# A gated recurrence and a mixture of experts on one core: ScalarE normalises the first two row tiles of the next group ahead of the current group's exponentials

## The chip, the cores and the metric

The kernel runs on one core of one Trainium2 chip. The metric is the device time of one execution in microseconds (us); several executions are summarised by their median. The engines are called by their short names: PE is TensorE (matmuls; PEld is its weight load), ACT is ScalarE, DVE is VectorE, POOL is GpSimd, SP is SyncE.

## The reference

Input x has 4 x 2048 tokens of 256 numbers. Every token is layer-normalised (xn), and two branches start from xn:

```
xn = (x - mean) / sqrt(var + 1e-5)
combined = xn @ W_in + b_in                       # 256 embed + 8 state inputs
gate = sigmoid(combined @ W_g + b_g)
state[t] = gate[t]*state[t-1] + (1-gate[t])*state_in[t]     # 2048 steps per sequence
s = concat(embed, states) @ W_out + b_out
scores = softmax(xn @ wg.T)                       # 32 experts in 8 groups of 4
# keep the 4 best groups, of these the 4 best experts; at most 1280 tokens for an expert
y = sum over the chosen experts of weight * (silu(xn@w1) * (xn@w3)) @ w2
z = (silu(xn@sw1) * (xn@sw3)) @ sw2               # shared expert, every token
out = x + s * silu(y + z)
```

## The kernel before, in words

The 8192 tokens form 64 tiles of 128 rows, 32 pairs of two tiles (p = 0 to 31) and 16 groups of four tiles (g = p // 2). The kernel has two stages. In the first one (some 30 to 460 us of the trace) every pair is normalised, transposed and split into a high and a low part, goes through the shared expert and the gate projection, and the router chooses four experts for each token; POOL then scatters the normalised rows into `slot_rows` in HBM, sorted by expert. In the second stage PE runs the experts' matmuls over these rows, and POOL adds the results into `y_sum`. A short tail forms the output. The change lies in the first stage alone.

Each engine has its own program in a fixed order, and engines wait for each other by semaphores. In the first stage all of them loop over the pairs; i is 0 for the first pair of a group and 1 for the second.

- **ACT** (loop over `p` in the scalar block, the order that the change edits): `xhigh(p+1)` (L1179) copies the transposed rows to the high part; `take_s` (L1157); `silu(p)` (L1185); `take_logits_t`, `gates`, `take_logits` (L1164, L1209 to L1213, L1172) of pair p+1; for i = 0 `exps(g)` (L1149, the exponentials of the group's 4 x 32 scores, with an activation table load ahead) and in groups 0, 2, 6 and 10 `norm_sd` (L1104, a square root, with a table load of its own); `states_high(p+1)` (L1219, L1220); `normalise` of two tiles of group g+1 (L1115, two instructions); `take_z(p-1)` (L1200); `act_high(p)` (L1191).
- **normalise** writes `rows[slot]`, which is one of four buffers. It waits for the scale and shift of the group (`norm_ready`), for groups 4 and later for the scatters of the group that had the buffer before (`scattered`), and for group 1 for 18 stores with which SP fills `slot_rows` from the same buffer (`prefilled`, L458).
- **DVE** (loop over `p`): `xlow(p+1)` (L1425, the low part), for i = 0 `route_centre` (L1476, L1477), `recurrence(p+1)` (L1440, L1448), `gate_act(p)` (L1431), `states_low(p+1)` (L1453), `route_groups` and `route_experts` (L1484 to L1508), `act_low(p)` (L1435), in some groups `statistics` (L1346); for i = 1 the rest of the routing (L1516 to L1555) comes first.
- **PE** (loop over `p`): `transpose_tokens(p+1)` (L860, waits for the normalised rows), `add_states(p)` (L935, waits for `states_high` and `states_low`), the first half of `up(p)` (L876 to L878, makes `h1`), then `gate_inputs(p+1)` (L956 to L958, waits for `xhigh` and `xlow`), `down(p-1)` (L894 to L896), `logit_transposes(p+1)` (L965), for i = 1 `positions`, the second half of `up(p)`, and `s_inputs(p+1)` (L925 to L927).
- **POOL** issues 16 scatters for each group (L766), spaced by `hold`, which waits for a semaphore: two of these waits are for `take_logits`, others for `act_high`, `act_low` and the end of `up`.
- **SP** fills `slot_rows` with zero rows ahead of the first scatter, stores z and loads what the second stage needs.

The two places that matter most for the change, as they stand in the kernel:

```
def normalise(g, tiles):
    slot = g % SLOTS
    sc.wait_ge(norm_ready, norm_chunk(g) + 1)
    if g >= SLOTS:
        sc.wait_ge(scattered[slot], g // SLOTS * SCATTERS + 16)
    elif g == 1:
        sc.wait_ge(prefilled, 16 * PREFILLS)
```

Of the kernel before, what the change touches and what calls it, by code (L numbers as in the profile page):

```python
# [21 lines left out]
GROUPS = N // GN  # L22
# [42 lines left out]
def build(nc, x, w_in, b_in, w_g, b_g, w_out, b_out, wg, w1, w2, w3, sw1, sw2, sw3, out):  # L65
    ctx = ExitStack()
    with ctx:
# [247 lines left out]
        def first_raw(n):  # L315
            return s_all[:, TILES - 6 + 2 * n:TILES - 4 + 2 * n, :]
# [26 lines left out]
        def norm_chunk(g):  # L343

            return next(n for n, groups in enumerate(NORM_CHUNKS) if g in groups)
# [5 lines left out]
        def norm_column(g):  # L351
            return g % SLOTS * GT

        def region(i):

            return slice(i * PAIR, i * PAIR + PAIR)
# [727 lines left out]
        def _(sc):  # L1084
# [16 lines left out]
            def norm_sd(chunk):  # L1101
                sc.wait_ge(var_ready, chunk + 1)
                cols = norm_cols(chunk)
                av(sd[:, cols], sd[:, cols], ACT.Sqrt).then_inc(sd_ready, 1)  # L1104
# [8 lines that stand above are left out]
                for t in tiles:  # L1113
                    c = norm_column(g) + t
                    av(rows[slot][:, t, 0:D], x_all[:, g * GT + t, :], ACT.Identity, bias=shift[:, c:c + 1],  # L1115
                       scale=rstd[:, c:c + 1]).then_inc(xn_ready, 1)
# [30 lines left out]
            def exps(g):  # L1147
                sc.wait_ge(centred, g + 1)
                av(ex[:, :, :], ex[:, :, :], ACT.Exp).then_inc(exp_ready, 1)  # L1149

            def take_s(p):

                if p == A_PAIRS - 3:
                    sc.wait_ge(wl_ready, 6)
                for t in range(2):
                    sc.wait_ge(ls_ready, 2 * p + t + 1)
                    av(s_all[:, 2 * p + t, :], ls[t][:, 0:D], ACT.Copy).then_inc(ls_taken, 1)  # L1157

            def take_logits_t(p):

                sc.wait_ge(gb_ready, p + 1)
                if p > 0:
                    sc.wait_ge(lg_ready, p)
                av(logits_t[:, :], gb[LOGIT_ROW:GATE_COLS, 0:PAIR], ACT.Copy).then_inc(lt_ready, 1)  # L1164

            def take_logits(p):

                g, i = divmod(p, 2)
                sc.wait_ge(lg_ready, p + 1)
                if g > 0:  # L1170
                    sc.wait_ge(centred, g)
                av(logits[:, 2 * i:2 * i + 2, :], xt[:, 0:2 * E].rearrange("p (t e) -> p t e", t=2), ACT.Copy  # L1172
                   ).then_inc(lg_taken, 1)

            def xhigh(p, cols, wait=None):
                sc.wait_ge(xt_ready, p + 1)
                if wait is not None:
                    sc.wait_ge(*wait)
                av(xh[:, :, cols], xt[:, :].rearrange("p (k t) -> p k t", k=KD), ACT.Copy).then_inc(xh_ready, 1)  # L1179

            def silu(p):
                sc.wait_ge(h1_ready, p + 1)
                if not is_zero(p):
                    sc.wait_ge(actl_ready, 2 * p)
                av(act[:, :], h1[:, :], ACT.Silu).then_inc(silu_ready, 1)  # L1185

            def act_high(p):
                sc.wait_ge(act_ready, p + 1)
                if not is_zero(p):
                    sc.wait_ge(down_ready, p)  # L1190
                av(acth[:, :], act[:, :], ACT.Copy).then_inc(acth_ready, 2)  # L1191

            def take_z(p):
                sc.wait_ge(down_ready, p + 1)
                if p == A_PAIRS - 1:
                    av(last_z.rearrange("p t c -> p (t c)"), yb[:, :], ACT.Copy).then_inc(z_ready, 2)
                    return
                if not is_zero(p):
                    sc.wait_ge(z_stored, 16 * p)
                av(yw[:, :, :].rearrange("p t c -> p (t c)"), yb[:, :], ACT.Copy).then_inc(z_ready, 2)  # L1200

            def gates(p):

                sc.wait_ge(gb_ready, p + 1)
                if is_zero(p):
                    sc.wait_ge(wl_ready, 3)
                else:
                    sc.wait_ge(states_ready, p)
                av(gate, gb[0:SD, 0:PAIR], ACT.Tanh, bias=gate_bias[:, :], scale=0.5).then_inc(tanh_ready, 1)  # L1209
                sc.wait_ge(tanh_ready, p + 1)  # L1210
                av(omg, gate, ACT.Copy, bias=0.5, scale=-0.5).then_inc(omg_ready, 1)
                sc.wait_ge(omg_ready, p + 1)
                av(gate, gate, ACT.Copy, bias=0.5, scale=0.5).then_inc(gate_ready, 1)  # L1213

            def states_high(p, i):
                sc.wait_ge(states_ready, p + 1)
                if not is_zero(p - 1):
                    sc.wait_ge(ls_ready, 2 * p - 2)
                av(state_hl[0:SD, region(i)], states[:, region(i)], ACT.Copy).then_inc(state_high, 1)  # L1219
                av(state_hl[64:64 + SD, region(i)], states[:, region(i)], ACT.Copy).then_inc(state_high2, 1)  # L1220
# [10 lines left out]
            for p in range(A_PAIRS):  # L1231
                g, i = divmod(p, 2)
                has_next = p < A_PAIRS - 1
                if has_next:
                    xhigh(p + 1, region(1 - i), (h3_ready, p) if p > 0 else None)
                take_s(p)
                silu(p)
                if has_next:
                    take_logits_t(p + 1)
                    gates(p + 1)  # L1240
                    take_logits(p + 1)
                if i == 0:
                    exps(g)
                    if g in (0, 2, 6, 10):
                        norm_sd(norm_chunk(g + 2))
                if has_next:
                    states_high(p + 1, 1 - i)
                if g < GROUPS - 1:
                    normalise(g + 1, range(2 * i, 2 * i + 2))
                if p > 0:  # L1250
                    take_z(p - 1)
                act_high(p)
                if p in FIRST_SPLITS:
                    n = FIRST_SPLITS.index(p)
                    sc.wait_ge(first_loaded, 48)
                    av(w_hl[0][:, 2 * n, :, :], first_raw(n), ACT.Copy).then_inc(wh_ready, 1)
# [543 lines left out]
```

## Time and profile before

| what | before |
|---|---|
| median of 3 executions | 1218.88 us (1212.69 to 1219.15) |
| profiled execution, its own time | 1217.78 us |
| its span | 1216.0 us |
| PE busy in the span | 1009.5 us (83%) |
| DVE, POOL, ACT busy | 794.2, 727.6, 587.8 us |
| mean granted PE clock | 0.917 |

The span runs from the first to the last instruction of the profiled execution; its own time is 1.8 us longer. In the profile's lines, L12 is line 12 of the kernel, "out<-in" are the names of the tiles, and the part in square brackets is the idle time of the engine just ahead of the instruction with what ended it. "remote" there, and "another core or an unknown queue" in the chain of waits, mean that the profile finds no instruction that ended at the moment when the awaited semaphore changed.

### The profile page before, as it was taken

The page shows a single profiled execution, that of the slowest core. Times are in us where ns is not written, and L with a number is a line of the kernel's source. Part 1 is how long each engine was busy: PE and PEld are TensorE (multiplying, and loading weights), DVE is VectorE, ACT ScalarE, POOL GpSimd, SP SyncE. Part 2 cuts the span into 40 slices and gives each one's busy share as a digit, 9 for nine tenths or more (in the row PEclk, how much of TensorE's full clock was granted, in tenths as well). Part 3 has the DMA queues.
Part 4 walks back from the last instruction along what each step waited for, and adds up shares of the span by engine and source line. Part 5 has one row for each costly group of instructions (what it writes and reads, how often), then busy time and mean ns, then how long its engine had stood idle before and what let it go on. Part 6 is the DMA issues. An engine that isn't in the chain of part 4 may idle for free.

```text
span 1216.0 us, 29759 instructions
## 1 busy us (share of the span) xinstructions
PE 1009.5 (83%) x7995; PEld 982.6 (81%) x7995; DVE 794.2 (65%) x2558; ACT 587.8 (48%) x1116; POOL 727.6 (60%) x572
## 2 busy tenths in 40 slices
PE   6776777787675766889999999999999999999910
PEld 4776676676675765889999999999999999999910
DVE  5666656665563643666766677777777777776767
ACT  4656656555665641344444444444444444444432
POOL 1155555566564663647766666666666666666554
PEclk9888888888888886999999999999999999999955
DMA  9922332233232335789978788879887888887788
GB/s 274 282 101 106 115 109 102 102 119 108 104 114 96 111 128 153 148 160 184 173 165 163 144 184 189 173 161 194 174 197 151 178 167 179 169 172 154 155 224 300
DMA packets 173493, 194.11 MB, mean 160 GB/s; under 512 B 19785, under 2 KB 165234, under 8 KB 173426
## 3 DMA queue, kind: packets, MB, share of 16 engines
q1 hardware_dynamic: 119488, 121.81, 34.2%
q0 software_dynamic: 53312, 71.50, 31.3%
q8 instruction: 30, 0.49, 0.2%
q14 instruction: 37, 0.30, 0.1%
q10 hardware_dynamic: 626, 0.01, 0.0%
HBM read 91.10 MB, written 105.79 MB: 162 GB/s over the span
## 4 chain that ended last, share of the span: by engine, by line
PE 64%; another core or an unknown queue 10%; DVE 7%; ACT 6%; issue 6%; DMA 3%; SPq 2%; DVEq 0%; ACTq 0%; POOL 0%; POOLq 0%
PE h L876 12%; PE h L878 12%; PE h L877 12%; PE xt L860 6%; PE yb L896 6%; PE yb L894 6%; PE yb L895 6%; DVE s_all L1774 2%; DVE s_all L1771 2%; DMA slot_rows<-rows 1%; ACT rows L1115 1%; DVE act L1431 1%; DMA y_sum<-y_more,y_idx 1%; PE ls L935 1%
## 5 line engine op out<-in xcount | busy, mean ns | idle before, releaser
L876 PE MATMUL h<-xh,w_hl 128*128 (+1 forms) x1392 | 420.6, 302 | 14.1 <-DVE xl L1425 13.0
L730 POOL DMA_INDIRECT y_sum<-y_more,y_idx x208 | 330.4, 1589 | 161.3 <-DVE y_more L1702 104.9
L878 PE MATMUL h<-xl,w_hl 128*128 (+1 forms) x1392 | 404.6, 291 | 0.0
L877 PE MATMUL h<-xh,w_hl 128*128 (+1 forms) x1392 | 403.0, 290 | 0.0
L766 POOL DMA_INDIRECT slot_rows<-rows,dest_idx x256 | 255.4, 998 | 201.7 <-ACT logits L1172 81.6
L876 PEld LDWEIGHTS h<-xh,w_hl 128*128 128x128 f32 x1392 | 275.1, 198 | 16.5 <-issue 15.4
L877 PEld LDWEIGHTS h<-xh,w_hl 128*128 128x128 f32 x1392 | 275.5, 198 | 0.0
L878 PEld LDWEIGHTS h<-xl,w_hl 128*128 128x128 f32 x1392 | 275.0, 198 | 0.0
L1191 ACT ACTIVATE acth<-act 128x512 fp32r<-128x512 f32 x174 | 109.8, 631 | 324.1 <-PE yb L896 288.2
L1435 DVE TENSOR_TENSOR actl<-act,acth 128x512 fp32r<-128x512 f32 x174 | 120.4, 692 | 182.7 <-ACT acth L1191 144.6
L894 PE MATMUL yb<-w_hl,acth 128*128 128x256 f32 x696 | 199.6, 287 | 12.5 <-DVE y_more L1702 8.6
L896 PE MATMUL yb<-w_hl,actl 128*128 128x256 f32 x696 | 199.3, 286 | 0.0
L895 PE MATMUL yb<-w_hl,acth 128*128 128x256 f32 x696 | 199.2, 286 | 0.0
L1185 ACT ACTIVATE act<-h 128x512 f32<-128x512 f32 x174 | 104.2, 599 | 136.1 <-remote 59.3
L860 PE MATMUL xt<-ident,rows 128*128 128x128 f32 x660 | 104.6, 283 | 56.3 <-ACT rows L1115 52.7
L1425 DVE TENSOR_TENSOR xl<-xt,xh 128x512 f32 (+1 forms) x174 | 119.2, 685 | 44.8 <-ACT xh L1179 40.4
L894 PEld LDWEIGHTS yb<-w_hl,acth 128*128 128x128 f32 x696 | 135.4, 195 | 13.3 <-issue 13.3
L895 PEld LDWEIGHTS yb<-w_hl,acth 128*128 128x128 f32 x696 | 134.8, 194 | 0.0
L896 PEld LDWEIGHTS yb<-w_hl,actl 128*128 128x128 f32 x696 | 134.8, 194 | 0.0
L860 PEld LDWEIGHTS xt<-ident,rows 128*128 128x128 f32 x660 | 78.7, 146 | 60.7 <-ACT rows L1115 55.9
L730 POOL DMA_INDIRECT y_sum<-yw,y_idx x60 | 95.8, 1597 | 53.2 <-DVE yw L1702 32.9
L1431 DVE TENSOR_TENSOR act<-act,h 128x512 f32<-128x512 f32 x174 | 117.8, 677 | 10.8 <-remote 9.0
(232 smaller groups left out, 1462.9 us busy)
## 6 DMA issues: line engine op xcount, KB each, us to landing
rows<-slot_rows SPq DMA_DIRECT2D x133, 289.0 KB
raw<-L_ffn_w SPq DMA_DIRECT2D x100, 256.0 KB
slot_rows<-rows SPq DMA_DIRECT2D x47, 289.0 KB, 9.7
x_all<-L_attn_x SPq DMA_DIRECT2D x16, 512.0 KB, 7.1
out<-s_all SPq DMA_DIRECT2D x32, 256.0 KB, 4.7
y_sum<-yw SPq DMA_DIRECT2D x31, 256.0 KB
slot_rows<-rows,dest_idx POOLq DMA_INDIRECT x256
y_sum<-y_more,y_idx POOLq DMA_INDIRECT x208
```

The lines of the kernel that those rows point to most:

```text
L730: pool.indirect_dma_start(y_dram, bass.IndirectOffsetOnAxis(y_index(buf, t), 0), y_out[buf][:, t, :], None, bounds_check=token_bound, oob_ ...
L766: pool.indirect_dma_start(slot_rows, bass.IndirectOffsetOnAxis(dest_idx[slot][:, t, k:k + 1], 0), rows[slot][:, t, :], None, bounds_check= ...
L860: last = nc.tensor.transpose(xt[:, k * PAIR + t * P:k * PAIR + t * P + P], rows_t[:, t, k * P:k * P + P], ident[:, :])
L876: mm(out, high, xh[:, k, cols], start=(k == 0), stop=False)
L877: mm(out, low, xh[:, k, cols], start=False, stop=False)
L878: ins = mm(out, high, xl[:, k, cols], start=False, stop=(k == KD - 1))
L894: mm(dst, acth[:, c:c + P], wts[:, 4, k, :], start=(k == 0), stop=False)
L895: mm(dst, acth[:, c:c + P], wts[:, 5, k, :], start=False, stop=False)
L896: ins = mm(dst, actl[:, c:c + P], wts[:, 4, k, :], start=False, stop=(k == KD - 1))
L1425: v.tensor_tensor(xl[:, :, cols], xt[:, :].rearrange("p (k t) -> p k t", k=KD), xh[:, :, cols].bitcast(F32), ALU.subtract).then_inc(xl_rea ...
L1431: v.tensor_tensor(act[:, :], act[:, :], h3[:, :], ALU.mult).then_inc(act_ready, 1)
L1435: v.tensor_tensor(actl[:, :], act[:, :], acth[:, :].bitcast(F32), ALU.subtract).then_inc(actl_ready, 2)
```

## The change

For i = 0, the two instructions of `normalise(g + 1, range(2))` move ahead of `exps(g)`, `norm_sd` and `states_high(p + 1)`. For i = 1 nothing moves. Nothing is added or removed, and no other engine's program changes.

```
--- before.py
+++ after.py
@@ -1240,13 +1240,15 @@
                     gates(p + 1)
                     take_logits(p + 1)
                 if i == 0:
+                    if g < GROUPS - 1:
+                        normalise(g + 1, range(2))
                     exps(g)
                     if g in (0, 2, 6, 10):
                         norm_sd(norm_chunk(g + 2))
                 if has_next:
                     states_high(p + 1, 1 - i)
-                if g < GROUPS - 1:
-                    normalise(g + 1, range(2 * i, 2 * i + 2))
+                if i == 1 and g < GROUPS - 1:
+                    normalise(g + 1, range(2, 4))
                 if p > 0:
                     take_z(p - 1)
                 act_high(p)
```

ACT's program in group 0, first pair, from `take_logits(1)` on, before (in brackets the semaphores that an instruction waits for):

```order
L1172 ACTIVATE logits<-xt 128x64 [waits lg_ready]
L1149 ACT_TABLE_LOAD
L1149 ACTIVATE ex<-ex 128x128 [waits centred]
L1104 ACT_TABLE_LOAD
L1104 ACTIVATE sd<-sd 128x8 [waits var_ready]
L1219 ACTIVATE state_hl<-raw 8x256 [waits states_ready]
L1220 ACTIVATE state_hl<-raw 8x256
L1115 ACTIVATE rows<-x_all,shift,rstd 128x256 [waits prefilled,norm_ready]
L1115 ACTIVATE rows<-x_all,shift,rstd 128x256
L1191 ACTIVATE acth<-act 128x512 [waits act_ready]
```

The same place with the change:

```order
L1172 ACTIVATE logits<-xt 128x64 [waits lg_ready]
L1115 ACTIVATE rows<-x_all,shift,rstd 128x256 [waits prefilled,norm_ready]
L1115 ACTIVATE rows<-x_all,shift,rstd 128x256
L1149 ACT_TABLE_LOAD
L1149 ACTIVATE ex<-ex 128x128 [waits centred]
L1104 ACT_TABLE_LOAD
L1104 ACTIVATE sd<-sd 128x8 [waits var_ready]
L1219 ACTIVATE state_hl<-raw 8x256 [waits states_ready]
L1220 ACTIVATE state_hl<-raw 8x256
L1191 ACTIVATE acth<-act 128x512 [waits act_ready]
```

The two rows of L1115 stand ahead of both table loads, the exponentials, the square root and the copies of the states, and their wait for `prefilled` stands there with them.

ACT's program in group 3, first pair, before:

```order
L1172 ACTIVATE logits<-xt 128x64 [waits centred,lg_ready]
L1149 ACT_TABLE_LOAD
L1149 ACTIVATE ex<-ex 128x128 [waits centred]
L1219 ACTIVATE state_hl<-raw 8x256 [waits ls_ready,states_ready]
L1220 ACTIVATE state_hl<-raw 8x256
L1115 ACTIVATE rows<-x_all,shift,rstd 128x256 [waits scattered0,norm_ready]
L1115 ACTIVATE rows<-x_all,shift,rstd 128x256
L1200 ACTIVATE yw<-yb 128x512 [waits z_stored,down_ready]
```

The same place with the change:

```order
L1172 ACTIVATE logits<-xt 128x64 [waits centred,lg_ready]
L1115 ACTIVATE rows<-x_all,shift,rstd 128x256 [waits scattered0,norm_ready]
L1115 ACTIVATE rows<-x_all,shift,rstd 128x256
L1149 ACT_TABLE_LOAD
L1149 ACTIVATE ex<-ex 128x128 [waits centred]
L1219 ACTIVATE state_hl<-raw 8x256 [waits ls_ready,states_ready]
L1220 ACTIVATE state_hl<-raw 8x256
L1200 ACTIVATE yw<-yb 128x512 [waits z_stored,down_ready]
```

The same two rows pass one table load, the exponentials and the two copies of the states; what follows from L1200 on keeps its place.

## Rows read from the trace of the kernel before

**Rows 1.** Waits, 30 to 520 us: engine, line <- releaser: us in total, times, longest

```profile
ACT act L1185 <- remote: 59.3, 14, 9.6
...
PE xt L860 <- ACT rows L1115: 52.7, 16, 5.9
...
DVE act L1431 <- remote: 9.0, 3, 3.5
```

**Rows 2.** Timeline of ACT in group 0: start us, us, instruction [idle before <-releaser]

```profile
35.67 1.28 ACT L1149 ACT_TABLE_LOAD   x1
36.97 0.31 ACT L1149 ACTIVATE ex<-ex 128x128 f32<-128x128 f32 x1
...
38.71 0.40 ACT L1219 ACTIVATE state_hl<-raw 8x256 fp32r<-8x256 f32 x1
...
40.98 1.09 ACT L1115 ACTIVATE rows<-x_all,shift,rstd 128x256 f32<-128x256 f32 x2 [1.43 <-DMA slot_rows<-rows]
41.98 0.61 ACT L1191 ACTIVATE acth<-act 128x512 fp32r<-128x512 f32 x1
...
46.26 0.60 ACT L1185 ACTIVATE act<-h 128x512 f32<-128x512 f32 x1 [0.54 <-PE h L878]
```

**Rows 3.** Timeline of DVE in group 0

```profile
39.14 0.41 DVE L1453 TENSOR_TENSOR state_hl<-raw,state_hl 8x256 fp32r<-8x256 f32 x1 [0.76 <-ACT state_hl L1219]
...
41.41 0.29 DVE L1508 TENSOR_TENSOR masked<-ex,g_keep 128x128 f32<-128x128 f32 x1
42.69 0.69 DVE L1435 TENSOR_TENSOR actl<-act,acth 128x512 fp32r<-128x512 f32 x1 [0.99 <-ACT acth L1191]
...
45.03 0.66 DVE L1425 TENSOR_TENSOR xl<-xt,xh 128x512 fp32r<-128x512 f32 x1
```

**Rows 4.** Timeline of PE in group 0

```profile
42.12 1.11 PE L860 MATMUL xt<-ident,rows 128*128 128x128 f32 x4 [4.55 <-ACT rows L1115]
42.89 0.78 PE L935 MATMUL ls<-wo,state_hl 128*128 128x256 f32 x2
...
46.02 0.41 PE L956 MATMUL gb<-xh,wgh 128*96 128x256 f32 x1
```

**Rows 5.** Timeline of ACT in group 3

```profile
116.79 1.28 ACT L1149 ACT_TABLE_LOAD   x1
...
118.83 0.42 ACT L1219 ACTIVATE state_hl<-raw 8x256 fp32r<-8x256 f32 x1 [0.43 <-DVE raw L1448]
...
119.71 1.09 ACT L1115 ACTIVATE rows<-x_all,shift,rstd 128x256 f32<-128x256 f32 x2
...
129.00 0.60 ACT L1185 ACTIVATE act<-h 128x512 f32<-128x512 f32 x1 [4.86 <-remote]
```

**Rows 6.** Timeline of all engines in group 3

```profile
117.59 0.97 POOL L766 DMA_INDIRECT slot_rows<-rows,dest_idx  x1 [4.19 <-ACT logits L1172]
...
119.55 0.41 DVE L1453 TENSOR_TENSOR state_hl<-raw,state_hl 8x256 fp32r<-8x256 f32 x1
...
120.86 0.66 PE L860 MATMUL xt<-ident,rows 128*128 128x128 f32 x4 [0.70 <-ACT rows L1115]
...
123.43 0.33 PE L956 MATMUL gb<-xh,wgh 128*96 128x256 f32 x1 [0.24 <-issue]
...
126.51 0.97 POOL L766 DMA_INDIRECT slot_rows<-rows,dest_idx  x1 [0.30 <-issue]
```

**Rows 7.** Timeline of all engines at the end of group 6

```profile
206.66 0.97 POOL L766 DMA_INDIRECT slot_rows<-rows,dest_idx  x1 [1.22 <-issue]
...
210.49 0.97 POOL L766 DMA_INDIRECT slot_rows<-rows,dest_idx  x1 [0.30 <-issue]
...
212.44 0.22 ACT L1172 ACTIVATE logits<-xt 128x64 f32<-128x64 f32 x1 [1.24 <-remote]
```

**Rows 8.** Timeline of all engines in group 12

```profile
361.14 0.66 PE L860 MATMUL xt<-ident,rows 128*128 128x128 f32 x4 [1.32 <-ACT rows L1115]
...
372.70 0.60 ACT L1179 ACTIVATE xh<-xt 128x512 fp32r<-128x512 f32 x1 [10.61 <-remote]
```

More of the change, by code:

```diff
@@ L1242, in _ @@
                 if i == 0:
+                    if g < GROUPS - 1:
+                        normalise(g + 1, range(2))
                     exps(g)
@@ L1247, in _ @@
                     states_high(p + 1, 1 - i)
-                if g < GROUPS - 1:
-                    normalise(g + 1, range(2 * i, 2 * i + 2))
+                if i == 1 and g < GROUPS - 1:
+                    normalise(g + 1, range(2, 4))
                 if p > 0:
```

## The prediction

> **What bounds the kernel now.** I read the waits first, then the timelines of one group after another, and last the chain of waits of each. The waits show what the change is after: PE stands 16 times, once a group, for rows that ACT normalises, 52.7 us in all [rows 1]. A second entry there is larger: the SiLU of L1185 waits 59.3 us for a "remote" releaser [rows 1]. Whether the first entry is worth anything depends on the second, so I followed one plain group through.
>
> In group 3 ACT has taken the logits at 116.8 us, loads the table, computes the exponentials, waits 0.43 us for the recurrence, copies the states and normalises from 119.71 on [rows 5]. PE transposes at 120.86 after 0.70 us of idling; the matmuls that the SiLU of the next pair needs are over when PE goes on with L956 at 123.43 [rows 6]. Yet the SiLU starts at 129.00, after 4.86 us of idling [rows 5]. What ended just before is a run of eight scatters on POOL, from 117.59 to 126.51 + 0.97 = 127.48 [rows 6]. The reader is to see that the run starts right after the logits were taken, which is ahead of everything that the change moves, and that the SiLU comes 1.5 us after the run's end. I found the same in seven groups (1, 3, 4, 5, 7, 9 and 11), with 0.7 to 1.5 us each time. PE's news of finished work seems to reach the others only when the run is over. In these groups the clock of the group is POOL's run, not the normalisation.
>
> The other groups have their own ties to POOL. In 2, 6 and 10 the next logits come about 1 us after a second run of four: in group 6 it starts at 206.66, its last scatter ends at 211.46, and L1172 starts at 212.44 with a remote wait [rows 7]. In 8, 13 and 14 the multiply of L1431 waits for a remote releaser, 9.0 us in three waits [rows 1], and DVE comes to the low part of the states (L1453), which PE needs, only behind it. In group 12 the transposes are over at 361.80, and ACT hears of it at 372.70 [rows 8].
>
> Group 0 is different. POOL has nothing to scatter yet, so its engines time each other directly. And there the normalisation stands 1.43 us for a DMA: 18 stores that fill the slots from the same buffer, which end just before 40.98 us [rows 2].
>
> **The change part by part.**
>
> *Group 0: the wait moves ahead of other work.* The stores do not end earlier because ACT asks earlier. So the normalisation still starts at 40.98 and ends at 42.07 [rows 2]. But the table load of the exponentials, which started at 35.67, now stands behind it and starts at 42.08: 6.4 us later. Behind it in the same order come the exponentials, the second table load, the square root and the copies of the states, which start at 38.71 + 6.4 = 45.1 instead of 38.71 [rows 2].
>
> Who waits for these: DVE's L1453 for the states, started at 39.14 [rows 3], now at 45.1 + 0.4 = 45.5, done at 46.0. PE then adds the states at 46.0 instead of 42.89 [rows 4], 3.1 us late. On DVE the routing and L1435 and L1425 are queued behind L1453. From L1453's start to that of L1508 it took 41.41 - 39.14 = 2.27 us; L1508 takes 0.29; L1435 can follow at 48.1, since L1191 (0.61 us [rows 2]), right behind the copies, is over by 46.6; from L1435's start to L1425's start it was 45.03 - 42.69 = 2.34 us (the statistics between), and L1425 takes 0.66 [rows 3]. That is 48.1 + 2.34 + 0.66 = 51.1 us. PE's gate matmuls (L956) need this low part; they started at 46.02, right behind the up matmuls [rows 4], and will start at 51.1: 5.1 us late. The SiLU at 46.26 [rows 2] waits for the up matmuls alone, is 3.1 us late and not last. Everything that ends group 0 (logits, gates, placing, the first scatter) follows from the gate matmuls, so the first scatter comes 5.1 us later, and with it all POOL runs of later groups.
>
> Bounds: 3.1 us, if only PE's own path counted, and 6.4 us, the whole shift of the exponentials. I take 5.1, by the DVE rows.
>
> Here a rule speaks against the change. The first switch of tables took 36.97 - 35.67 = 1.30 us from load to exponential [rows 2]. The Trainium skill, page ScalarE: Activation LUTs, section "What ACT_TABLE_LOAD costs", adds a drain of some 1.38 us to every load of 1.28. By it two switches behind the wait would cost 2.8 us more, 7.9 in place of 5.1, as an estimate from that page. The row shows no such drain, so I stay with the row.
>
> *Plain groups: PE's wait shrinks, but by little.* With the normalisation first, the two rows are ready 119.71 - 116.79 = 2.9 us earlier. PE's next step after the transposes is to add the states, and these now come later: the normalisation takes 1.09, and the table load and exponentials 118.83 - 0.43 - 116.79 = 1.6 [rows 5], so the copy starts at 119.5 instead of 118.83, L1453 at 119.9 instead of 119.55 [rows 6], and PE can add the states at 120.4. Before, that was behind the transposes, at 120.86 + 0.41 = 121.3. So at most 0.9 us of the 2.9 is left, and DVE runs 0.4 us late. In the seven groups of the long run the SiLU waits for POOL in any case: 0. In 8, 13 and 14 DVE's L1453 is tied to the remote wait: 0. Group 12: 0, see the rivals.
>
> *Groups 2, 6 and 10* have the square root as well, so ACT has no waiting to save there: the sum of its work up to L1191 is the same, and POOL's second run, which waits for L1191, starts when it did: 0.
>
> *What moves besides.* The two instructions issue no DMA. Their wait for earlier scatters moves ahead too, by some 3 to 4 us; in the trace of before none of the normalisations waited for a scatter, and the buffer is four groups old, so I cost it at nothing. If that cover were gone, the exponentials would be late by as much as the scatter.
>
> *Sum.* 1217.78 (the profiled execution's own time) + 5.1 = 1222.9 us. The profiled execution is 1.1 us below the median of the three runs, so against the median the same step would read 1224.0.
>
> **The rivals.**
>
> *Faster: PE's wait is the bound.* If the remote waits are only slack and each group follows the transposes, the eleven plain groups give 0.9 us each and the three with a square root 0.4 each, since there the copies and transposes are further apart: 11.1 us. 1222.9 - 11.1 = 1211.8 us. For it: the 52.7 us [rows 1]. Against it: the SiLU that stays behind for 4.86 us after PE is done [rows 5, 6]. The Trainium skill, page Perfetto Trace Analysis, section "Optimization Strategy", would have one find the gaps of the busiest engine and make what they wait for start sooner. That is this rival, whose price is the 11.1 us above; the trace agrees that PE has the gaps, not that they set the time.
>
> *Faster: group 12 alone.* Its 10.61 us wait begins with transposes done only at 361.80 [rows 8]. They would be done 1.3 us earlier. If their news then comes before the hold begins, the pair's gate matmuls and down matmuls run inside the hold, and up to 4 us are saved: 1218.9 us. For it: in group 3 L956 heard of the low part 5.8 us into a run with only 0.24 us of waiting [rows 6]. Against it: the matmuls that PE had ended by then in the same run were not heard of before 129.00 [rows 5].
>
> *Slower: DVE falls behind in every group.* The states copy later delays L1453 and the whole routing behind it, 0.4 us in eleven plain groups and 1.09 us in the three with a square root, where nothing was waited for: 4.4 + 3.3 = 7.7 us. 1222.9 + 7.7 = 1230.6 us. It decides where the low part (L1425) reaches PE's gate matmuls last: in group 3 PE waited 0.24 us there already [rows 6]. Against it: in the groups with a long run, what the gate matmuls made is heard of only after the run.
>
> **How the numbers follow.** Forecast 0.57, PE bound 0.12, group 12 0.14, DVE behind 0.17. The likeliest is 1222.9 us, with 1220.9 to 1224.2 as its own range from the bounds 3.1 and 6.4. For 8 in 10 I take 1212 to 1229: both faster rivals, and the slower one if a good half of the groups fall behind. A measurement of this kernel can tell about 0.5% (6.1 us) from no change. The slower rival (0.17) and about a fifth of the forecast, at its upper end with some scatter, are slower by more than that: 0.28. Faster by more is the first rival, part of which stays inside, with scatter: 0.10. Within: 0.62.
>
> **What would show it.** Right: the normalisation of group 0 still starts near 41 us behind its DMA; the exponentials of group 0 start near 43.4 instead of 36.97; the first scatter is about 5 us later; in groups 3, 4 and 5 the distance from the logits to the SiLU (in group 3, 116.8 to 129.00 us [rows 5]) stays as it is; PE's total wait on L1115 falls from 52.7 us, and a new wait on L1453 takes much of its place. Wrong: the distance from the logits of one group to those of the next shrinks in the plain groups (first rival) or grows (the slower one), or the first scatter comes at its old time.

## The result

The changed kernel takes 1226.52 us (median of 38 executions, 1211.27 to 1233.91) beside 1219.0 us of the kernel before on the same chip (38 executions, 1203.13 to 1233.01). The ratio is 1.0057 with a 95% interval of 1.0033 to 1.0080, so the change costs 6.9 us (4.0 to 9.8). The ratio compares means and leaves out executions in the slower state (over 1.5% above the fastest of their kernel), so it is not the quotient of the two medians, which are 7.5 us apart. The forecast was 1222.9 us, 5.1 us more than the profiled execution before. The point value lies just past the 0.5% that I had set as the bound of "no change". The profiled execution of the changed kernel took 1221.78 us (span 1220.0 us, mean granted PE clock 0.909); it is one of the shorter ones, 4.7 us below its median.

In the changed kernel all lines behind line 1244 have numbers that are two higher: L1453 is now L1455, L1435 is L1437, L1425 is L1427, L1431 is L1433.

Group 0, timeline of ACT after the change (start us, us, instruction, in brackets the idle time before it):

```profile
40.77 1.09 ACT L1115 ACTIVATE rows<-x_all,shift,rstd 128x256 f32<-128x256 f32 x2 [7.30 <-DMA slot_rows<-rows]
41.88 1.28 ACT L1149 ACT_TABLE_LOAD   x1
43.17 0.31 ACT L1149 ACTIVATE ex<-ex 128x128 f32<-128x128 f32 x1
...
44.91 0.40 ACT L1219 ACTIVATE state_hl<-raw 8x256 fp32r<-8x256 f32 x1
...
48.59 1.28 ACT L1185 ACT_TABLE_LOAD   x1 [1.16 <-DVE actl L1437]
49.88 0.60 ACT L1185 ACTIVATE act<-h 128x512 f32<-128x512 f32 x1
```

The same stretch, timeline of DVE:

```profile
45.34 0.41 DVE L1455 TENSOR_TENSOR state_hl<-raw,state_hl 8x256 fp32r<-8x256 f32 x1 [9.16 <-ACT state_hl L1219]
...
47.82 0.69 DVE L1437 TENSOR_TENSOR actl<-act,acth 128x512 fp32r<-128x512 f32 x1
...
50.16 0.66 DVE L1427 TENSOR_TENSOR xl<-xt,xh 128x512 fp32r<-128x512 f32 x1
```

And PE:

```profile
41.91 1.12 PE L860 MATMUL xt<-ident,rows 128*128 128x128 f32 x4 [4.70 <-ACT rows L1115]
...
45.90 0.76 PE L935 MATMUL ls<-wo,state_hl 128*128 128x256 f32 x2 [2.87 <-DVE state_hl L1455]
...
50.91 0.33 PE L956 MATMUL gb<-xh,wgh 128*96 128x256 f32 x1 [1.69 <-issue]
```

ACT stands 7.30 us for the stores instead of 1.43 [rows 2]. The exponentials start at 43.17 instead of 36.97, the states at 44.91 instead of 38.71 [rows 2], L1455 at 45.34 instead of 39.14 [rows 3], and PE reaches the gate matmuls at 50.91 instead of 46.02 [rows 4]: 4.89 us late where 5.1 was forecast. POOL's first scatter comes at 57.80 us; before it came at 53.39, so 4.41 us are left. The other 0.48 us come back on PE: the 18 matmuls from L956 on take 2.28 us up to L965 (50.91 to 53.19) where they took 2.76 before (46.02 to 48.78). The granted clock was 1.00 (2.4 GHz) from 50.9 to 53.2 us here, after PE had worked from 45.90 on with a pause of 1.69 us; before, it was 0.50 (1.2 GHz) from 46.0 to 47.2 us, where PE had worked since 42.12, after 4.55 us of idling.

In these two profiles the 4.41 us do not simply travel to the end. The last scatter comes 1.8 us later (499.22 us; before 497.41), and the rest of the execution takes 2.2 us longer (720.8 us; before 718.6). That the loss stems from group 0 rests on the runs below, not on this pair of traces.

The waits of the first stage (30 to 520 us) after the change:

```profile
ACT act L1185 <- remote: 35.2, 11, 6.4
PE ls L935 <- DVE state_hl L1455: 34.2, 11, 6.0
...
ACT logits_t L1164 <- remote: 18.9, 8, 3.7
...
PE xt L860 <- ACT rows L1115: 12.2, 8, 4.7
```

PE's wait for the rows falls from 52.7 us [rows 1] to 12.2, and a wait of 34.2 us for the states takes its place. The remote wait of the SiLU falls from 59.3 us [rows 1] to 35.2, and a remote wait of the next step, the copy of the gate matmuls' result (L1164), grows from 5.7 us to 18.9. Group 4 shows how, on ACT and POOL:

```profile
148.49 0.22 ACT L1172 ACTIVATE logits<-xt 128x64 f32<-128x64 f32 x1 [2.58 <-remote]
...
156.62 0.60 ACT L1185 ACTIVATE act<-h 128x512 f32<-128x512 f32 x1 [0.43 <-PE h L878]
...
158.52 0.97 POOL L766 DMA_INDIRECT slot_rows<-rows,dest_idx  x1 [0.30 <-issue]
...
160.87 0.38 ACT L1164 ACTIVATE logits_t<-gb 32x256 f32<-32x256 f32 x1 [3.66 <-remote]
```

PE's gate matmuls of this pair, at the same place:

```profile
156.27 0.28 PE L958 MATMUL gb<-xl,wgh 128*96 128x256 f32 x1
```

The SiLU now starts 7.9 us after the logits' end; before, it started 12.1 us after it in this group. But the gate matmuls end at 156.55 us and ACT takes their result only at 160.87, 1.4 us after the run of eight scatters (158.52 + 0.97 = 159.49). Of the 4.2 us that ACT gains at the SiLU it gives most back one instruction later: from these logits to the next it takes 14.05 us, 0.5 us less than before (14.59).

### The profile page after: what moved, and what is told of

Read it like the earlier page. It is cut to its first block, busy times and chain, and to the rows that moved or that the text cites. A ratio compares the mean times of both kernels' runs of the same rounds, so it can differ in the third digit from the quotient of the medians.

```text
span 1220.0 us, 29759 instructions
## 1 busy us (share of the span) xinstructions
PE 1007.5 (83%) x7995; PEld 979.1 (80%) x7995; DVE 793.3 (65%) x2558; ACT 586.3 (48%) x1116; POOL 728.6 (60%) x572
## 3 DMA queue, kind: packets, MB, share of 16 engines
q1 hardware_dynamic: 119488, 121.81, 34.2%
## 4 chain that ended last, share of the span: by engine, by line
PE 66%; another core or an unknown queue 10%; DVE 8%; issue 5%; ACT 5%; DMA 3%; SPq 2%; DVEq 0%; ACTq 0%; POOL 0%; POOLq 0%
PE h L878 12%; PE h L876 12%; PE h L877 12%; PE yb L894 6%; PE yb L896 6%; PE yb L895 6%; PE xt L860 5%; DVE s_all L1776 2%; DVE s_all L1773 2%; DMA slot_rows<-rows 1%; PE gb L958 1%; PE ls L935 1%; DMA y_sum<-y_more,y_idx 1%; DVE act L1433 1%
## 5 line engine op out<-in xcount | busy, mean ns | idle before, releaser
L1437 DVE TENSOR_TENSOR actl<-act,acth 128x512 fp32r<-128x512 f32 x174 | 120.4, 692 | 181.5 <-ACT acth L1191 140.0
L1427 DVE TENSOR_TENSOR xl<-xt,xh 128x512 f32 (+1 forms) x174 | 119.2, 685 | 47.7 <-ACT xh L1179 40.1
L894 PEld LDWEIGHTS yb<-w_hl,acth 128*128 128x128 f32 x696 | 137.0, 197 | 16.4 <-issue 16.4
L895 PEld LDWEIGHTS yb<-w_hl,acth 128*128 128x128 f32 x696 | 136.4, 196 | 0.0
L1433 DVE TENSOR_TENSOR act<-act,h 128x512 f32<-128x512 f32 x174 | 117.8, 677 | 15.4 <-remote 13.9
L1179 ACT ACTIVATE xh<-xt 128x512 f32 (+1 forms) x174 | 103.1, 593 | 30.1 <-remote 21.6
L860 PE MATMUL xt<-ident,rows 128*128 128x128 f32 x660 | 100.1, 274 | 16.3 <-ACT rows L1115 12.2
```

Of the source, the lines that this page charges most:

```text
L860: last = nc.tensor.transpose(xt[:, k * PAIR + t * P:k * PAIR + t * P + P], rows_t[:, t, k * P:k * P + P], ident[:, :])
L894: mm(dst, acth[:, c:c + P], wts[:, 4, k, :], start=(k == 0), stop=False)
L895: mm(dst, acth[:, c:c + P], wts[:, 5, k, :], start=False, stop=False)
L1427: v.tensor_tensor(xl[:, :, cols], xt[:, :].rearrange("p (k t) -> p k t", k=KD), xh[:, :, cols].bitcast(F32), ALU.subtract).then_inc(xl_rea ...
L1433: v.tensor_tensor(act[:, :], act[:, :], h3[:, :], ALU.mult).then_inc(act_ready, 1)
L1437: v.tensor_tensor(actl[:, :], act[:, :], acth[:, :].bitcast(F32), ALU.subtract).then_inc(actl_ready, 2)
```

## The experiments

Three theories stand in the expectations. **A**: the wait in group 0 is the whole loss, and in the later groups POOL's run of scatters sets the time. **B**: DVE gets the states late in every group and falls behind. **C**: PE's wait for the normalised rows sets the pace. Each ratio is against the kernel before on the same chip; 0.1% is 1.2 us.

### The change everywhere but in group 0, and in group 0 alone

Everywhere else (1218.47 us, kernel before 1217.46 us):

```
-                    if g < GROUPS - 1:
+                    if 0 < g < GROUPS - 1:
                         normalise(g + 1, range(2))
```

with the old place kept for group 0. 

> The change in groups 1 to 14 alone; in group 0 the normalisation of group 1 keeps its old place. Theory A (the whole loss is the work queued behind the 18 stores in group 0, some 4.4 to 5.1 us): no change against the kernel before, within 2 us, and the first scatter at its old time. Theory B (in every later group DVE falls behind by the late states copy): still 2 to 8 us slower than before, with the first scatter at its old time. Theory C (PE's wait on the normalised rows sets the pace, and group 0 hides the gain): up to 11 us faster than before.

Measured: ratio 1.0023 (0.9986 to 1.0061). The first scatter comes at 52.24 us, as in the old order.

Group 0 alone (1225.72 us):

```
-                    if g < GROUPS - 1:
+                    if g == 0:
                         normalise(g + 1, range(2))
```

with the old place kept for the others. 

> The change in group 0 alone. Theory A: slower than before by all that the change costs, 4.4 to 5.1 us at the first scatter and at the end. Theory B: slower by 4.4 to 5.1 us, and the whole change by more than that. Theory C: slower by 4.4 to 5.1 us, and the whole change by less.

Measured: ratio 1.0060 (1.0031 to 1.0088), as much as the full change. Its first scatter comes at 59.14 us. Group 0 is what can be resolved of the loss; for groups 1 to 14 the interval still leaves room for anything from a gain of 1.7 to a loss of 7.4 us.

### The stores out of the way

The 18 stores fill the slots from another buffer, which is normalised only for group 3, so that group 1's normalisation has no store to wait for. Once with the change, once with the order of before:

```
+        fill_rows = rows[3][:, 0:2, :]
...
-                             zero_rows).then_inc(prefilled, 16)
+                             fill_rows).then_inc(prefilled, 16)
...
-                elif g == 1:
+                elif g == 3:
                     sc.wait_ge(prefilled, 16 * PREFILLS)
```

With the change: 

> The change, with the 18 stores of zero rows taken from the first half of the buffer of group 3 in place of that of group 1, so that the normalisation of group 1 has no DMA to wait for and group 3 has the wait, long after the stores have landed. Theory A: the loss goes, and group 0 gains the PE wait that it had before as well (4.55 us at most): 0 to 5 us faster than before, 5 to 10 us faster than the change. Theory B: 0 to 5 us slower than e4. Theory C: faster than e4 by up to 11 us.

With the order of before: 

> The kernel before, with the zero rows taken from the buffer of group 3 in the same way. The wait of 1.43 us in group 0 goes: 1 to 2 us faster than before by every theory. Theory A: e3 within 2 us of this. Theory B: e3 slower than this by 2 to 8 us. Theory C: e3 faster than this.

Measured: 1220.89 us, ratio 1.0005 (0.9970 to 1.0039), with the change; 1217.97 us, ratio 0.9997 (0.9967 to 1.0027), without it. ACT in group 0, with the change and the other buffer:

```profile
35.53 1.08 ACT L1116 ACTIVATE rows<-x_all,shift,rstd 128x256 f32<-128x256 f32 x2
36.62 1.28 ACT L1150 ACT_TABLE_LOAD   x1
37.92 0.31 ACT L1150 ACTIVATE ex<-ex 128x128 f32<-128x128 f32 x1
```

The normalisation has no wait in front of it, the exponentials come 5.25 us earlier in the span than with the change and the stores (although ACT's first SiLU is 2.2 us later in this execution: 32.47 us, 30.32 with the stores), and no loss is left that these runs resolve. In the order of before, taking the stores away gains nothing that these runs can resolve.

### The wait alone

The order of before, with only the wait moved ahead of the exponentials:

```
                 if i == 0:
+                    if g == 0:
+                        sc.wait_ge(prefilled, 16 * PREFILLS)
                     exps(g)
```

> The kernel before, with one wait for the 18 stores (prefilled) put ahead of the exponentials of group 0; no instruction of the normalisation moves. Theory A (the wait in group 0 is the whole loss): the table load of the exponentials starts near 41.0 us, the first scatter comes 4.5 to 5.7 us later than with the kernel before at the same start, and the time is 3.5 to 6.5 us above the kernel before (ratio 1.003 to 1.0055), as with the change in group 0 alone. Theory B (the moved instructions themselves, 1.09 us ahead of DVE's work) would leave out the loss of this kernel: within 2 us of the kernel before if the order and not the wait costs.

Measured: 1227.26 us beside 1221.24, ratio 1.0030 (1.0000 to 1.0059). ACT in group 0:

```profile
33.40 1.28 ACT L1149 ACT_TABLE_LOAD   x1 [0.72 <-DVE ex L1479]
39.75 0.31 ACT L1149 ACTIVATE ex<-ex 128x128 f32<-128x128 f32 x1 [5.06 <-DMA slot_rows<-rows]
```

Part of the expectation missed: the table load is not behind the wait, it stands ahead of it at 33.40 us, so the exponentials follow the stores at once. The expected 4.5 to 5.7 us at the first scatter missed as well. The first scatter comes 14.6 us after the stores' end (54.39 - 39.75). In the nine profiles that keep the normalisation of group 0 in its old place, in the order of before and with these stores, it comes 11.7 to 12.4 us after them (before: 53.39 - 40.98 = 12.4); with the whole move it is 17.0 us (57.80 - 40.77) and, with group 0 alone, 18.6 (59.14 - 40.58). So the wait alone costs some 2 to 3 us, and the move of the whole step behind it 4.6 to 6.9 us: the normalisation (1.09) and a table load (1.28) that now stand behind the stores would make up most of the difference; this split is argued from their durations.

### The rows one pair earlier: PE's wait without any delay

The first two tiles of a group are normalised at the end of the pair before, behind `act_high`; groups 1, 2, 4, 8 and 12 keep their place.

```
-                if g < GROUPS - 1:
-                    normalise(g + 1, range(2 * i, 2 * i + 2))
+                if i == 0 and g + 1 in AT_ONCE:
+                    normalise(g + 1, range(2))
+                if i == 1 and g < GROUPS - 1:
+                    normalise(g + 1, range(2, 4))
...
                 act_high(p)
+                if i == 1 and g + 2 < GROUPS and g + 2 not in AT_ONCE:
+                    normalise(g + 2, range(2))
```

> The kernel before, with the first two row tiles of the next group normalised one pair earlier still, at the end of the pair before, for all groups but 1, 2, 4, 8 and 12 (these stay where the kernel before has them). Nothing is put ahead of the exponentials or of the states, and group 0 is untouched, so neither theory A nor theory B has a loss here. Theory A (POOL's run of scatters times the group): PE's waits for L1115 fall to less than a third of 52.7 us, the SiLU goes on starting about 1 us after the run of eight, time within 3 us of the kernel before (ratio 0.9975 to 1.0025). Theory C (PE's wait for the rows sets the pace): ten groups give 0.9 to 2.9 us each, 9 to 29 us faster (ratio 0.976 to 0.993).

Measured: 1227.83 us beside 1221.24, ratio 1.0039 (1.0012 to 1.0066). Waits:

```profile
ACT act L1186 <- remote: 41.4, 15, 11.1
ACT logits_t L1165 <- remote: 41.0, 16, 3.7
...
PE xt L861 <- ACT rows L1116: 15.1, 5, 3.5
```

PE's wait falls from 52.7 us [rows 1] to 15.1, and the kernel is not faster but 1.5 to 8 us slower. Theory C, which had it 9 to 29 us faster, is refuted. The Trainium skill, page Perfetto Trace Analysis, section "Optimization Strategy", has one find the gaps of the busiest engine and let what they wait for start sooner. Here that did not pay: 37.6 us of PE's waits for these rows went and the time did not follow. PE's busy time from 55 to 430 us did not rise (268.3 us; before 272.8), so its gaps only moved; the remote wait of ACT's L1165 rose from 5.7 us (L1164 before) to 41.0. That it became slower no theory had foreseen. The three second runs of POOL that were broken into four and four scatters before (groups 2, 6 and 10 [rows 7]) are whole runs of eight here, and so are the runs of groups 8, 13 and 14, of which only six came in a row before; this would fit with A, but no run isolates it: this cause stays open.

### A pause in POOL's run

Thirty additions on a spare register of POOL, between the second and third scatter of the run of eight, or between the sixth and seventh:

```
                     elif t == 2 and g < GROUPS - 1:
                         hold(h3_ready, 2 * g + 3)
+                        for _ in range(30):
+                            pool.reg_add(idle, idle, 1)
```

> The kernel before, with 30 additions on a spare register of POOL in each group, between the second and the third of the run of eight scatters: a pause of some 1 to 3 us, with nothing else changed. Theory A (the run's end releases the SiLU): in groups 3, 4 and 5 the SiLU still comes 0.7 to 1.5 us after the run's last scatter, and is later by the pause; about seven groups pay it, 7 to 15 us slower for a pause of 1 to 2 us (ratio 1.006 to 1.012). Theory C (PE's rows or ACT's own order set the pace and POOL has slack): same within 2 us.

> The same 30 additions, but between the sixth and the seventh of the run of eight scatters. PE's up matmuls of the pair are done by then. If it is only the end of the whole run that releases the SiLU (theory A as worded), it is later by the pause as in the run with the pause after the second scatter, 7 to 15 us slower. If any stretch in which POOL issues no scatter lets the held news through (theory A with a gap), the SiLU of groups 3, 4 and 5 starts in or right behind the pause, some 2 us ahead of the run's end, the run itself ends later by the pause, and the time is between 6 us faster and 4 us slower. Theory C: same within 2 us, with the SiLU where it was.

Measured: ratio 0.9988 (0.9958 to 1.0018) and 0.9996 (0.9972 to 1.0020). They tell nothing, as there was no pause. POOL in group 3, with the additions between the sixth and the seventh scatter:

```profile
124.23 0.97 POOL L770 DMA_INDIRECT slot_rows<-rows,dest_idx  x1 [0.31 <-issue]
125.51 0.97 POOL L770 DMA_INDIRECT slot_rows<-rows,dest_idx  x1 [0.30 <-issue]
```

The distance is 1.28 us with the additions as without them (126.51 - 125.24 is 1.27 before); it is 1.28 us in the other run too. Whether they ran beside a scatter is not shown.

### A wait that breaks the run

POOL waits between the sixth and seventh scatter until PE has made the gate matmuls of the next pair, which is what ACT needs behind the SiLU:

```
                     elif t == 3 and g < GROUPS - 1:
                         hold(actl_ready, 2 * (2 * g + 3))
+                        if g < GROUPS - 2:
+                            pool.wait_ge(gb_ready, 2 * g + 5)
```

> The kernel before, with one more wait on POOL, in each group but the last two, between the sixth and the seventh of the run of eight scatters: for PE's gate matmuls of the next pair (gb_ready). It makes the break that the 30 additions did not make. Theory A with a gap (any stretch in which POOL issues no scatter lets PE's held news through): in groups 3, 4 and 5 the SiLU starts about 1 us behind the sixth scatter instead of the eighth, some 2 us earlier after the logits than before; the groups that took 26.8 to 28.8 us from logits to logits take 1 to 2 us less, those of 25.1 to 25.9 us, whose runs are already broken, stay; seven to eight groups give 7 to 14 us (ratio 0.9885 to 0.994). Theory A as worded (the end of the whole run releases the SiLU): the run ends later by the wait, 0 to 7 us slower (ratio 1.0 to 1.006). Theory C (PE's wait for the rows sets the pace): within 2 us of the kernel before.

Measured: 1201.09 us (6 executions, 1196.59 to 1207.72) beside 1220.03, ratio 0.9857 (0.9817 to 0.9896): 17 us faster than the kernel before, by a wait that is added, and more than the 7 to 14 us that the theory with a gap expected. POOL and ACT in group 3:

```profile
111.96 0.22 ACT L1174 ACTIVATE logits<-xt 128x64 f32<-128x64 f32 x1 [2.60 <-remote]
...
119.39 0.97 POOL L768 DMA_INDIRECT slot_rows<-rows,dest_idx  x1 [0.30 <-issue]
121.58 0.60 ACT L1187 ACTIVATE act<-h 128x512 f32<-128x512 f32 x1 [1.72 <-PE h L880]
121.92 1.05 POOL L768 DMA_INDIRECT slot_rows<-rows,dest_idx  x1 [1.56 <-PE gb L960]
122.21 0.38 ACT L1166 ACTIVATE logits_t<-gb 32x256 f32<-32x256 f32 x1
...
123.88 0.20 ACT L1174 ACTIVATE logits<-xt 128x64 f32<-128x64 f32 x1
```

The SiLU starts 1.2 us behind the sixth scatter (119.39 + 0.97 = 120.36), in the gap, 9.4 us after the logits' end instead of 12.2 [rows 5, 6]. PE had ended its up matmuls at 120.07, so ACT heard of them after 1.5 us; before, it took 5.8 us (123.20 to 129.00 [rows 5]). The SiLU's remote wait falls from 59.3 us [rows 1] to 18.1 in all. The new wait leaves a gap of 0.9 to 2.5 us in nine of the fourteen runs; in the other five it adds no more than 0.1 us. ACT takes the gates' result right behind it, without a wait, and the next logits at 123.88, 11.9 us after the last. From the logits of pair 3 to those of pair 23 it took 256.4 us instead of 271.2: 14.8 us in ten groups; in the two kernels with the additions, whose scatters kept their distance, that stretch took 278.4 and 278.2 us, so single profiles of the old order differ by 7 us here. From 55 to 430 us the granted PE clock was 0.90 instead of 0.85 (means over parts at 1.2 and parts at 2.4 GHz); how much of the gain that is, these runs do not separate.

### The last four scatters later

Instead of that wait, POOL's own wait for the logits is moved from the middle of the last tile's four scatters to their front: six scatters, then ten.

```
                     elif t == 3 and g < GROUPS - 1:
                         hold(actl_ready, 2 * (2 * g + 3))
+                        if g < GROUPS - 2:
+                            hold(lg_taken, 2 * g + 5)
...
-                            elif t == 3 and g < GROUPS - 2:
-                                hold(lg_taken, 2 * g + 5)
```

> The kernel before, with POOL's wait for the logits of the next pair moved from the middle of the last tile's four scatters to their front: the run of eight becomes six, and the two that are taken away follow the logits with the other two. Theory A with a gap: the SiLU of groups 3, 4 and 5 starts about 1 us behind the sixth scatter, 2.5 us earlier than before, and the logits of the next pair are not held at all, so 1.5 to 3 us less for each of seven to eight groups, 10 to 20 us faster (ratio 0.984 to 0.992), if the two scatters that now come later do not hold something else: the next run starts 2.55 us later, which takes back up to that much in groups where it is POOL that is late, and then the time is between 3 us faster and 8 us slower. Theory C: within 2 us.

Measured: 1231.60 us, ratio 1.0101 (1.0064 to 1.0137): 12.3 us (7.8 to 16.7), slower than any branch of the expectation; the worst of them, 8 us, lies at the edge of the interval. The first half of it came true: the SiLU of group 3 starts 1.3 us behind the sixth scatter, and the logits behind it have no remote wait. The other run, now ten, takes it back. Its end, on POOL and ACT:

```profile
142.45 0.97 POOL L766 DMA_INDIRECT slot_rows<-rows,dest_idx  x1 [0.31 <-issue]
...
145.06 0.23 ACT L1172 ACTIVATE logits<-xt 128x64 f32<-128x64 f32 x1 [2.62 <-remote]
```

The logits of the other pair come 1.6 us after the tenth scatter, behind a remote wait of 2.62 us. The held time follows the run wherever it is put.

### The change with the run broken

The change in groups 1 to 14 and the wait on POOL together: the two edits above. 

> The change in groups 1 to 14 (not in group 0) together with the wait that breaks POOL's run. If POOL's run is what hid the gain of the change in the plain groups (theory A with a gap), the rows that are ready earlier now count: up to 0.9 us in each of ten groups, 3 to 9 us faster than the kernel with the broken run alone. If DVE's delay or PE's new wait for the states takes the gain (theory B), it is within 2 us of the broken run alone, or slower. Against the kernel before, theory C would have it 11 us faster (ratio 0.991), the same as without the wait on POOL.

Measured: 1209.38 us (7 executions, 1207.62 to 1212.44), ratio 0.9909 (0.9873 to 0.9944): on the same chip 8.3 us above the broken run alone (6.3 by the ratios), and all but one of its executions are slower than the slowest of that kernel (1207.72). With POOL's run out of the way the change does not gain, it costs, about what theory B had priced (7.7 us). One group, 3, shows where, on ACT, DVE and POOL:

```profile
117.24 0.20 ACT L1174 ACTIVATE logits<-xt 128x64 f32<-128x64 f32 x1
...
126.89 0.60 ACT L1187 ACTIVATE act<-h 128x512 f32<-128x512 f32 x1 [1.56 <-remote]
...
129.18 0.20 ACT L1174 ACTIVATE logits<-xt 128x64 f32<-128x64 f32 x1
...
133.32 0.17 DVE L1557 TENSOR_SCALAR dest_idx<-dest_top 128x16 uint32<-128x16 f32 x1
134.32 0.97 POOL L768 DMA_INDIRECT slot_rows<-rows,dest_idx  x1 [1.66 <-DVE dest_idx L1557]
...
142.93 0.22 ACT L1174 ACTIVATE logits<-xt 128x64 f32<-128x64 f32 x1 [3.29 <-remote]
```

Up to the next logits it takes 11.9 us, as with the broken run alone: the rows that are ready earlier give nothing. DVE's last step of the routing starts 16.1 us after the first logits here (133.32 - 117.24), and 15.3 us after them with the broken run alone (127.25 - 111.96). POOL waits for it, so the part of its next run that hangs on it starts 0.8 us later too, and the logits behind come 13.75 us after the ones before, instead of 11.7. Of these 2 us only 0.8 are the delay itself. The rest is that ACT took these logits 1.2 us after the run's last scatter here (140.74 + 0.97 = 141.71) and 0.5 us before its end (136.04) with the broken run alone. So DVE's delay shows in this group, but how much of the 6 to 8 us is due to it is open.

### The broken run and the rows one pair earlier

Both edits together. 

> The run with the normalisation one pair earlier and the wait that breaks POOL's run, together. With the broken run alone PE still waited 49.0 us for the rows of L1115, 17 times. Theory C held back (PE's wait for the rows sets the pace once POOL's run no longer holds the SiLU): ten groups give up to 0.9 to 2.9 us each, 5 to 20 us faster than the broken run alone, about 1181 to 1196 us beside a kernel before of 1220. Theory that the order of ACT is full (an earlier normalisation delays act_high or the SiLU of the pair it is moved into, as the run without the break lost 0.4%): 0 to 8 us slower than the broken run alone, 1201 to 1209 us.

Measured: 1201.35 us (6 executions, 1196.06 to 1209.13) beside 1223.32, ratio 0.9825 (0.9779 to 0.9871), against 0.9857 (0.9817 to 0.9896) with the broken run alone in another set of executions. The two can't be told apart, so neither theory of the expectation is supported: PE's wait for the rows does not pay even now, as far as this resolves, and the earlier normalisation does no harm. Both are the fastest versions found.

## Why the forecast came out as it did

- **Group 0** was right in its mechanism and nearly in each time: states copied at 44.91 (forecast 45.1), states added by PE at 45.90 (46.0), gate matmuls at 50.91 (51.1). One step missed without consequence: the SiLU was to wait for the up matmuls alone, but its table load waited 1.16 us for DVE's L1437, and it came 3.6 us late (49.88 - 46.26) instead of 3.1. The first scatter came 4.41 us late, not 5.1, as PE's clock gave 0.48 us back, which the sum did not have. The change in group 0 alone costs as much as the whole change, and with the stores out of the way no loss is left that can be resolved.
- **Its size**, 5.1 us, lies inside the interval of the whole change, 6.9 (4.0 to 9.8), and may be too small for a typical execution. I took the time from one execution, in which the stores ended later (40.98 us) than in the eight other profiles that keep group 0 in its old order (39.3 to 40.2), so part of the price stood already in that profile's own time. Against the end of the stores the first scatter is 4.6 to 6.9 us later, which reaches past my upper bound of 6.4.
- **The seven groups of the long run** were costed at 0, and 0 cannot be told from what the times show. But the reason missed a step: that the distance from the logits to the SiLU stays as it is in groups 3, 4 and 5 is wrong. It fell from 12.2 to 10.7 us, from 12.1 to 7.9 and from 12.2 to 7.8, and in all three the SiLU started before the run's end. What POOL's run held was not the SiLU as such; the hold moved to the gate matmuls, one step behind. A sign that the prediction had named as speaking for PE's wait as the bound did show, though weakly: from the logits of group 3 to those of group 6 it took 81.0 to 81.7 us in the three profiles with the change in these groups and unbroken runs, and 81.4 to 83.8 in the six of the old order of the rows. From group 1 to group 14 the two sets overlap (344.8 to 350.4 and 345.7 to 357.8 us), and the times show no gain.
- **The drain of table loads** was weighed rightly. The Trainium skill, page ScalarE: Activation LUTs, section "What ACT_TABLE_LOAD costs", adds a drain of some 1.38 us to each load that switches the tables. The trace does not show it here: in the changed kernel the first load behind the stores takes 43.17 - 41.88 = 1.29 us to its exponential.
- **PE's wait as the bound** is refuted: PE's wait for the rows fell by 40.5 us with the change and by 37.6 with the rows one pair earlier, and neither is faster.
- **Group 12** kept its hold: four waits of ACT's L1179 there and elsewhere sum to 21.6 us, the longest 11.1 (10.61 before [rows 8]).
- **DVE behind in every group** was not resolved in the kernel: the change outside group 0 measures 1.0023 (0.9986 to 1.0061), which leaves room for nothing and for nearly the whole 7.7 us. Once the run is broken, the same change costs 6 to 8 us. That POOL's run had covered this loss is a reading that these intervals allow but do not show.

## What to carry to other kernels

A reorder that serves the longest wait of the busiest engine must be read in its first iteration too: there a wait that had been the last in the order (stores still under way) became the first, and everything behind it paid. When a named wait shrinks and the time stays, look for the wait that took its place, one instruction further on; here it was the end of the same run of scatters. Where one engine's long run of work holds back the others, a wait put into that run, at the event that the others need next, can be worth more than a reorder around it: here it was worth 17 us, and no reorder alone brought a gain that these runs resolve.

## What the runs showed of the hardware

A run of scatters that POOL issues back to back, one every 1.27 us, goes with late news of PE: in seven groups of the kernel before, up matmuls that PE had ended within the run of eight are taken by ACT only 0.7 to 1.5 us after its last scatter, and with the change the gate matmuls of group 4 (ended 156.55) at 160.87. A wait added in the run let the SiLU of group 3 start 1.2 us into a gap of 1.56 us and made the kernel 1.4% faster; a run of ten instead of eight made it 1% slower. Not all news within a run is late. In the kernel before, in the second pair of group 3, PE's last up matmul ends at 138.86 and the SiLU follows at 139.14, during the third of six scatters that go back to back:

```profile
138.30 0.97 POOL L766 DMA_INDIRECT slot_rows<-rows,dest_idx  x1 [0.30 <-issue]
138.57 0.29 PE L878 MATMUL h<-xl,w_hl 128*128 128x256 f32 x1
139.14 0.60 ACT L1185 ACTIVATE act<-h 128x512 f32<-128x512 f32 x1 [0.78 <-PE h L878]
```

Nor is the hold exact to the run's end every time. In the run of ten scatters the SiLU starts at 137.77 after a remote wait of 2.62 us, while four more scatters are still to come. And with the broken run, PE's logit transposes of the second pair of group 3 started at 133.12 and took 0.31, and ACT took them at 135.57, 2.1 us late but 0.5 us ahead of the end of that run's last scatter (136.04). What in the chip holds the news was not found. Thirty register additions on POOL between two scatters took no time that shows: the distance stayed 1.28 us.
